# One exponential for a head pair's reciprocals and four products to normalise it, with row maxima and last roundings in other steps

**Trace summary.** How to read it: one execution, slowest core, us unless ns; L and a number is a source line. 1 busy time by engine, 2 the same in 40 slices (tenths; PEclk the granted TensorE clock), 3 DMA queues, 4 the chain that set the end, 5 groups by cost and what they waited for, 6 DMA issues and landing times.

```text
span 1561.6 us, 38406 instructions; the slowest of 8 cores (1557.9 to 1561.6 us)
## 1 busy us (share of the span) xinstructions
PE 1503.4 (96%) x12653; PEld 713.7 (46%) x12844; DVE 870.0 (56%) x1592; ACT 1099.3 (70%) x2382; POOL 828.5 (53%) x1234
## 2 busy tenths in 40 slices
PE   6899999999999999999999999999999999999998
PEld 3344444444444444444444444444444444444444
DVE  4646646465564745647456464654646456474364
ACT  5667777777556777777755777777775677777773
POOL 5337645456465645556546454564546645565264
PEclk9999999999999999999999999999999999999999
DMA  9986545646565363643746455364563735437232
GB/s 186 234 208 157 162 112 138 147 110 143 127 148 143 102 174 97 148 123 109 177 111 169 117 140 150 109 143 109 138 154 109 183 96 147 128 103 189 91 89 75
DMA packets 208889, 214.56 MB, mean 137 GB/s; under 512 B 139820, under 2 KB 140332, under 8 KB 208184
## 3 DMA queue, kind: packets, MB, share of 16 engines
q1 hardware_dynamic: 203512, 197.41, 48.0%
q0 software_dynamic: 5184, 14.68, 5.4%
HBM read 153.32 MB, written 37.75 MB: 122 GB/s over the span
## 4 chain that ended last, share of the span: by engine, by line
PE 88%; issue 4%; DVE 3%; POOL 2%; ACT 2%; SPq 1%; DMA 1%; DVEq 0%; POOLq 0%; ACTq 0%
PE dn L588 64%; PE oo L630 8%; PE sc L551 7%; PE de L621 5%; PE sc L536 4%; ACT p L672 1%; SPq L1122 1%; DVE p L831 1%; DVE u L790 1%; POOL xres L1004 1%; DMA xnfm<-xn 1%; DVE small L851 0%; DVE small L853 0%; POOL u L926 0%; DMA xpre<-x 0%
## 5 line engine op out<-in xcount | busy, mean ns | idle before, releaser
L672 ACT ACTIVATE p<-sc,kbias_sb 128x256 bf16<-128x256 f32 (+3 forms) x1392 | 603.2, 521 | 262.8 <-PE sc L551 260.6
L588 PE MATMUL dn<-xnfm,wqk 128*128 128x512 bf16 x1855 | 434.6, 379 | 11.3 <-issue 7.3
L831 DVE TENSOR_TENSOR p<-p,tri_sb 128x512 bf16<-128x512 bf16 (+1 forms) x608 | 276.4, 455 | 118.3 <-ACT p L684 112.6
L926 POOL TENSOR_TENSOR u<-u,xres 128x256 f32<-128x256 f32 x240 | 170.1, 729 | 286.6 <-DVE u L805 286.5
L588 PEld LDWEIGHTS dn<-xnfm,wqk 128*128 128x128 bf16 x1920 | 178.4, 98 | 230.3 <-issue 31.9
L588 PE MATMUL dn<-wout_sb,ofm 128*128 128x512 bf16 x957 | 230.7, 380 | 14.8 <-issue 7.2
L588 PE MATMUL dn<-wv_sb,xnfm 128*128 128x512 bf16 x986 | 236.5, 379 | 4.0 <-issue 3.0
L588 PE MATMUL dn<-wq_sb,xqfm 128*128 128x512 bf16 x944 | 226.1, 379 | 2.0 <-DVE q L762 1.2
L718 ACT ACTIVATE rcp<-logs 64x256 f32<-64x256 f32 x512 | 212.3, 415 | 16.2
L762 DVE CAST k<-dn 128x512 bf16<-128x512 f32 x96 | 66.4, 691 | 217.4 <-PE dn L588 217.3
L684 ACT ACTIVATE p<-sc 128x1024 bf16<-128x1024 f32 (+3 forms) x152 | 145.6, 960 | 50.5 <-PE sc L536 50.4
(11 more groups left out here) (81 smaller groups left out, 1446.1 us busy)
## 6 DMA issues: line engine op xcount, KB each, us to landing
wqk<-w2bf SPq DMA_DIRECT2D x224, 256.0 KB, 3.7
xres<-x SPq DMA_DIRECT2D x64, 512.0 KB, 5.6
xpre<-x SPq DMA_DIRECT2D x62, 512.0 KB, 4.9
out<-u SPq DMA_DIRECT2D x124, 256.0 KB, 2.7
wqk<-w POOLq DMA_DIRECT2D x16, 256.0 KB, 6.0
w2bf<-wqk SPq DMA_DIRECT2D x16, 256.0 KB, 4.7
wq_sb<-w POOLq DMA_DIRECT2D x8, 256.0 KB, 10.9
wv_sb<-wv POOLq DMA_DIRECT2D x2, 1024.0 KB, 15.6
```

The source lines that it names most:

```text
L588: m = pe.matmul(out=dn[g % 2][:, :], lhsT=lhs, rhs=rhs, start=(k == 0), stop=(k == 7))
L672: m = act.activation(out=pbuf[b % NPB][:, 512 * hp + c0:512 * hp + c1], in_=sc[b % 2][:, 512 * hp + c0:512 * hp + c1], func=AF.Exp, bias=k ...
L831: dve.tensor_tensor(out=pt, in0=pt, in1=m, op=ALU.mult).then_inc(sems["MK"], 1)
L926: pool.tensor_tensor(out=u[:, 256 * q:256 * q + 256], in0=u[:, 256 * q:256 * q + 256], in1=buf[:, 512 * half + 256 * q:512 * half + 256 * ...
```

**Starting point.**

- time, median of 3 (lowest, highest): 1565.18 us (1564.99, 1565.26)
- the profiled execution: its time, span of its slowest core: 1563.25 us, 1561.6 us
- spans of the 8 cores: 1557.9 to 1561.6 us
- granted TensorE clock by core: 0.997 to 0.999
- busy: TensorE (PE): 1503.4 us, 96%
- busy: VectorE (DVE): 870.0 us, 56%
- busy: ScalarE (ACT): 1099.3 us, 70%
- busy: GpSimd (POOL): 828.5 us, 53%
- chain that ended last, share of the span by engine: PE 88%, issue 4%, DVE 3%, POOL 2%, ACT 2%

**Computes.**

```python
xn = _layernorm(x, axis=-1)
qkv = jnp.einsum('bse,fe->bsf', xn, w_in)            # 16 heads of 64
scores = jnp.einsum('bhnqd,bhnkd->bhnqk', qb, k2) * scale
scores = jnp.where(valid, scores + bias, -jnp.inf)   # window 512, ALiBi-like bias
p = jax.nn.softmax(scores, axis=-1)
out = jnp.einsum('bhnqk,bhnkd->bhnqd', p, v2)        # blocks of 512 queries, 1024 keys
attn = jnp.einsum('bse,fe->bsf', o, w_out)
# quantised layer
x_scale = jnp.maximum(jnp.max(jnp.abs(xn), axis=-1, keepdims=True), 1e-6) / 127.0
x_q = jnp.clip(jnp.round(xn / x_scale), -128, 127).astype(jnp.int8)
ffn = dot(x_q, weight_q.T) * x_scale * weight_scale + bias
x = x + attn + ffn
```

**Modification.** The reciprocals of a pair are no longer spread over a 128x512 tile by four ScalarE exponentials of 64x256. One exponential of 128x256 writes them as they lie in `logs`, and VectorE's one product of 128x512 becomes four of 64x256, each of which picks its 64 rows of `rcp`. Also, the row maxima of the next tile (`XN_AMAX`) go from step 4 to step 3 of slots 1 to 4, and the last tile's roundings (`LAST_MAKE`, two products-with-add and two roundings each) from (3,4), (4,4), (5,4), (6,3) to (3,3), (4,2), (5,3), (6,2).

```diff
-XN_AMAX = {(1, 4): 0, (2, 4): 1, (3, 4): 2, (4, 4): 3}
+XN_AMAX = {(1, 3): 0, (2, 3): 1, (3, 3): 2, (4, 3): 3}
...
-LAST_MAKE = {(3, 4): 0, (4, 4): 1, (5, 4): 2, (6, 3): 3}
+LAST_MAKE = {(3, 3): 0, (4, 2): 1, (5, 3): 2, (6, 2): 3}
...
-        rcp = sb("rcp", [128, 512], F32)
+        rcp = sb("rcp", [128, 256], F32)
...
                 lane.wait_ge("LN", n + 1)
-                for r0 in (0, 64):
-                    for q0 in (0, 64):
-                        m = act.activation(out=rcp[r0:r0 + 64, 4 * q0:4 * q0 + 256], in_=logs[q0:q0 + 64, :],
-                                           func=AF.Exp, scale=-1.0)
-                m.then_inc(sems["RC"], 1)
+                act.activation(out=rcp[:, :], in_=logs[:, :], func=AF.Exp, scale=-1.0).then_inc(sems["RC"], 1)
...
-                dve.tensor_tensor(out=ofm[t % 2][:, 512 * p:512 * (p + 1)], in0=oo[:, :], in1=rcp[:, :], op=ALU.mult
-                                  ).then_inc(sems["NM"], 1)
+                for r0 in (0, 64):
+                    for q0 in (0, 64):
+                        m = dve.tensor_tensor(out=ofm[t % 2][r0:r0 + 64, 512 * p + 4 * q0:512 * p + 4 * q0 + 256],
+                                              in0=oo[r0:r0 + 64, 4 * q0:4 * q0 + 256], in1=rcp[q0:q0 + 64, :], op=ALU.mult)
+                m.then_inc(sems["NM"], 1)
```

**Predicted.** TensorE was taken to bound the kernel, with only about 14 us of waits to win: 1565.2 us, less 3 us of ScalarE waits, plus 1 us of new VectorE waits, gives about 1563 us, within 1556 to 1570 us.

**Outcome.** Slower: a run takes 0.63% more time than it did.

The changed kernel takes 1574.4 us against 1564.9 us: the ratio is 1.0063 (95% interval 1.0052 to 1.0074), so it is slower by 0.6%, some 9.5 us. The profiled execution has a span of 1572.6 us on its slowest core, 11.0 us more than the 1561.6 us of before. The ratio compares fast executions alone; one of the six of the changed kernel took 1835.4 us, with a granted clock of 0.83 to 0.84 on one die.

The account below looks back on a forecast made before the run.

Parts of the forecast that it names:

- TensorE bounds the kernel, ScalarE's saving is off the path: Whole kernel: TensorE is busy for 96% of the span; ScalarE's some 160 us less does not lie on the path.
- The forecast of 3 us won there: TensorE's waits of 6.0 and 1.0 us for ScalarE's exponentials: a part goes, some 3 us.
- The prices of the instructions: Per pair: one exponential of about 0.42 us replaces 1.69 us; four products at 418 ns replace one of 681 ns.
- That the second bank of `dn` hides the delay of a copy: Mid-run step with a normalising: the next bank's copy starts some 0.45 us late, and TensorE does not feel it.
- about 1 us of new waits at VectorE: Whole kernel: the longer normalising adds about 1 us to TensorE's waits for VectorE.
- That no step 4 with a normalising grows, as the row maximum leaves it: Steps 4 that hold a normalising: the row maximum moves out, so none grows despite about 1.0 us more of products.
- The strongest counter-case: Step 0 of every second slot: longer normalising delays a bank's copy 0.2 us in 60 steps, 12 us; about 1574 us; slower: 0.19.
- The moved row maxima and roundings: Steps 4 with a normalising: the row maximum's leaving only keeps them from growing; no time of its own was forecast.

**Why the prediction was wrong.**

The measured outcome is 1574.4 us against 1564.9 us, 0.6% slower; forecast was 1563 us, with 1556 to 1570 us as the range, and a chance of 0.19 for a slower kernel. The main cause is one stretch of VectorE's fixed order in every tile: K copy, normalising of pair 3, mask, Q copy, mask, four small instructions for the row scales, and then the copy of the bank that the next output-projection group needs. The longer normalising makes that group wait 1.28 us in place of 0.51 us in ten of 16 tiles. With the old form put back for pair 3 alone, one of eight pairs, the kernel took 1554.5 us; with the four small instructions alone moved three steps back, 1557.4 us.

- **TensorE bounds the kernel, ScalarE's saving is off the path: right.** ScalarE's busy time fell by 167 us (1099.3 to 932.4 us), and all that shows of it on TensorE is a wait for exponentials that went from 6.0 to 2.9 us. The forecast of 3 us won there was right.
- **The prices of the instructions: right.** One exponential took 0.42 us, four products 419 ns each, 127 us more on VectorE in all. A form with 64 of 128 partitions and 256 columns costs what the columns cost: the halves double the columns that stream from 512 to 1024 for a pair, and the fixed part is paid four times. From 681 ns for 512 columns and 419 ns for 256 the columns cost 262 ns for 256 and the fixed part is 157 ns. The Trainium skill, "VectorE: DVE Perf Modes", section on the TRN2 errata, gives an fp32 tensor_tensor add of N columns as (N + 151) / 0.96 ns, and says that many small tiles pay the fixed part each time. By that formula 512 and 256 columns are estimated at 691 and 424 ns, and the trace agrees within 10 ns.
- **That the second bank of `dn` hides the delay of a copy: the step that failed.** It was read at one place, step 0 of slot 2, where VectorE had 0.54 us idle. There it held: after the change the idle time is gone and TensorE does not wait. But the list of waits already had 12 waits of 0.6 us for the quantised layer's copy, 11 of them at one other place, from step 4 of slot 4 to slot 5, where nothing was left to hide a delay in. What delays that copy against TensorE comes back as TensorE's wait: it came 0.88 us later, and the group 0.89 us, 0.77 us of it as a longer wait. These waits had been counted as time that could be won, and not as the mark of the place where it would be lost. The term "about 1 us of new waits at VectorE" measured 13 us: the waits for VectorE in the two lists go from 9.7 us (7.0 for the quantised layer, 1.2 for Q, 1.0 for the first V copy, 0.5 for masks) to 23.0 us.
- **That no step 4 with a normalising grows, as the row maximum leaves it: failed.** Between the starts of the K copy and the Q copy lay 2.83 us before (734.49 to 737.32) and 3.22 us after (738.24 to 741.46). The row maximum (1.13 us to the next start) left, but the products added 1.15 us (0.60 to 1.75) and the mask behind them 0.39 us (0.49 to 0.88). Also the row maximum now runs in front of the K copy, which starts 0.54 us later against TensorE's Q group. Both together are the 0.93 us by which the Q copy is late.
- **The strongest counter-case gave 1574 us by a mechanism of the right kind, but in the wrong place and size; that its number agrees with the measured one is luck.** It put 0.2 us on 60 steps 0 with statistics. It was 0.7 us on average in each of ten tiles, where steps 4, 0 and 1 run together, and in the first tiles of three sequences there were waits of 0.8 and 0.7 us that had not been there; what is left of the 13 us is single waits, most of them in the first, second and last tile.
- **The moved row maxima and roundings had no term of their own in the sum: wrong by 12 us.** They were taken only to make room for the longer normalising. Alone they made the kernel before faster, 1552.9 against 1564.7 us; the products alone made it slower, 1585.8 us. The two differences, -11.8 and +21.1 us, sum to +9.3 us, and both together measured +9.7 us against the same runs. The change's small net loss is a large loss less a large gain. Both show in the same queue: the waits for the `u` copy, 7.0 us before, are 0.6 us with the moved steps alone and 13.1 us with the products alone, and with the latter 17.5 us of waits for Q copies come up beside them.

Two things stay open. The first is the mask behind the four products, which takes 0.85 us where the one behind the single product took 0.57 us, and 0.41 us with the old form put back for pair 3 alone. The traces tell these cases apart by where the mask falls against GpSimd's instructions. In the changed kernel it starts at 740.58 us, beside a GpSimd instruction that ends at 741.16 us, and ends 0.27 us after that one; in the kernel before it starts at 735.70 us, beside one that ends at 736.00 us, and again ends 0.27 us after it; with pair 3 in its old form it starts in a gap between two of them. The first small instruction of the row scales is like it: it took 0.68 us before and after, beside a GpSimd instruction, and 0.15 us with pair 3 in its old form, where it starts in a gap. This is no rule for every case, as a mask at 733.44 us of the kernel before took 0.46 us though a GpSimd instruction had started 0.06 us ahead of it, and nothing was run to test it by itself. The Trainium skill, "GPSIMD Engine Reference", section 1, Specifications, says that GpSimd shares its SBUF interfaces with VectorE, with contention where a VectorE instruction has two SBUF inputs. The mask has two, and the trace agrees in so far as the masks changed in length while the products from PSUM kept their 419 ns. The mask isn't the main cause: with the scales moved it still took 0.85 us, and the kernel 1557.4 us.

The second is the 1.6 us between pair 3 in its old form (1554.5 us) and the moved steps alone (1552.9 us). They are what the products of the seven other pairs cost, and were not traced to a place.

**What to carry to other kernels.**

A bounding engine's wait for a side engine, however short, marks the place in that engine's order without slack: work added ahead of it there is paid once for each repetition, while the same work elsewhere is nearly free (seven of eight pairs cost 1.6 us in all, the eighth 20 us). So price a change by the stretch of the side engine's order that ends in such a wait, over all the steps that run together without idle time, and not by its busy share or by a place that looks typical. Where a change has two parts that act on the same stretch, time each alone: here the scheduling part alone was worth 12 us, and moving four tiny instructions 17 us.

**What the runs showed that was not expected.**

- In the lists of waits of before and after, "issue" stands as the releaser of 110 and more waits of TensorE, 18 us in all. Both traces, of the slowest core, hold 12653 products against 12844 weight loads. Another core of the same execution of the kernel before holds 12844 of each, and there "issue" is one wait of 0.3 us, with a span of 1559.1 us against 1561.6 us. So these waits are gaps of missing records (a gap of 0.16 us beside a group of seven products), and not time of the chip.
- The 12 visible waits of 7.0 us underrated what was to be had: taking the row maxima and roundings out of their steps brought 11.8 us. A wait of 1.2 us for a Q copy went as well; the rest of the difference was not placed.
